# A mixture-of-experts layer: six experts' weights are split in the experts' stage, in an order worked out on the chip, with slots of 256 and of 128 rows

**Profile.** How to read it: one execution, slowest core, us unless ns; L and a number is a source line. 1 busy time by engine, 2 the same in 40 slices (tenths; PEclk the granted TensorE clock), 3 DMA queues, 4 the chain that set the end, 5 groups by cost and what they waited for, 6 DMA issues and landing times. The chain is left out here.

```text
span 1092.1 us, 30100 instructions
## 1 busy us (share of the span) xinstructions
PE 925.8 (85%) x9792; PEld 676.3 (62%) x9793; DVE 704.0 (64%) x2190; ACT 541.6 (50%) x1031; POOL 599.2 (55%) x643
## 2 busy tenths in 40 slices
PE   1798854899998989988997129999999999999995
PEld 0334321456655655665564118989898989898984
DVE  7888874788888798888883115545454545454542
ACT  2556550477776767777776114434343434343431
POOL 7444310255576656666667522666666666666653
PEclk9887785799999999999998559999999999999998
DMA  7799963122234332333211022332323232323222
GB/s 229 246 306 313 317 216 94 50 69 72 78 78 72 77 76 70 77 75 78 68 36 35 21 78 23 46 55 43 53 43 53 43 53 43 53 43 53 44 45 29
DMA packets 110869, 97.06 MB, mean 89 GB/s; under 512 B 24666, under 2 KB 104666, under 8 KB 110621
## 3 DMA queue, kind: packets, MB, share of 16 engines
q1 hardware_dynamic: 92014, 70.50, 23.4%
q0 software_dynamic: 18752, 25.25, 13.1%
HBM read 59.33 MB, written 36.51 MB: 88 GB/s over the span
## 5 line engine op out<-in xcount | busy, mean ns | idle before, releaser
L925 DVE CUSTOM_DVE_ANT_0 junk<-psum,masks 128x384 bf16<-128x384 f32 (+1 forms) x512 | 260.0, 538 | 63.2 <-PE psum L1087 46.2
L887 ACT ACTIVATE probs<-psum 128x768 f32<-128x768 f32 (+1 forms) x256 | 200.7, 785 | 128.4 <-PE psum L1105 126.1
L1369 ACT ACTIVATE gel<-psum,b_col 128x256 f32<-128x256 f32 x312 | 131.0, 471 | 254.5 <-PE psum L1506 254.4
L1345 POOL DMA_INDIRECT out<-y,dst_row x78 | 158.4, 2030 | 157.3 <-DVE y L1456 138.6
L1506 PE MATMUL psum<-xT_e,w 128*128 128x256 f16 x1872 | 212.3, 274 | 2.8 <-ACT xT_e L1360 2.8
L1521 PE MATMUL psum<-w,h 128*128 x1872 | 210.6, 273 | 0.0
L1087 PE MATMUL psum<-ks,qz 112*128 112x384 f16 (+2 forms) x576 | 171.2, 317 | 41.6 <-DMA ks<-valid_row 23.0
L1506 PEld LDWEIGHTS psum<-xT_e,w 128*128 x1872 | 183.7, 98 | 25.3 <-issue 3.2
L1521 PEld LDWEIGHTS psum<-w,h 128*128 128x128 f16 x1872 | 181.6, 98 | 20.4
L815 POOL TENSOR_SCALAR_AFFINE_SELECT probs<-probs 128x512 f32<-128x512 f32 x120 | 76.7, 639 | 126.5 <-ACT probs L887 126.0
L1337 POOL DMA_INDIRECT xin<-x_rows,src_row x78 | 103.5, 1327 | 39.3 <-issue 23.5
(11 more groups left out here) (147 smaller groups left out, 1070.7 us busy)
## 6 DMA issues: line engine op xcount, KB each, us to landing
w_in<-w SPq DMA_DIRECT2D x32, 512.0 KB, 5.8
v_rows<-v_t SPq DMA_DIRECT2D x8, 544.0 KB
vs<-v_rows SPq DMA_DIRECT2D x16, 272.0 KB, 4.3
pe_xs<-pe_tab SPq DMA_DIRECT2D x32, 128.0 KB, 6.5
h_rows<-h_t SPq DMA_DIRECT2D x32, 128.0 KB, 5.8
q_stack<-qk SPq DMA_DIRECT2D x32, 128.0 KB, 2.5
k_stack<-qk SPq DMA_DIRECT2D x32, 128.0 KB, 2.6
ks<-k_stack SPq DMA_DIRECT2D x32, 128.0 KB, 2.8
```

The lines of the kernel that those rows point to most:

```text
L887: a_.activation(probs[:, p % 4, 0:n, :, :].rearrange("p j a t -> p (j a t)"), flat_pt(p)[:, 0:n * TWO], ACT.Exp, scale=SCALE).then_inc(s_e ...
L925: v_.tensor_tensor_reduce(out=junk[:, s % 2, 0:width], in0=psum[:, s % 2, 0:width], in1=masks[:, at:at + width], scale=1.0, scalar=-3.0e38 ...
L1345: nc.gpsimd.indirect_dma_start(k.out, bass.IndirectOffsetOnAxis(dst_row[:, u, h:h + 1], 0), y[:, u, h, :], None, compute_op=ALU.add).then_ ...
L1369: nc.scalar.activation(gel[:, u % 2, f, :], psum[:, bank, at:at + SLOT], ACT.Gelu_apprx_tanh, bias=k.b1_col[:, bass.ds(e * FC + f, 1)], sc ...
```

**Old kernel.**

| | us |
|---|---|
| median of three runs | 1092.39 |
| profiled execution | 1093.84, its span 1092.1 |
| TensorE busy | 925.8 (85%) |
| VectorE busy | 704.0 (64%) |
| ScalarE busy | 541.6 (50%) |
| GpSimd busy | 599.2 (55%) |
| DMA, read and written | 59.33 MB and 36.51 MB |
| matmuls with W1 (L1506) / with W2 (L1521) | 212.3 / 210.6 |
| low parts of the weights (L409), VectorE | 37.1 |
| high parts of the weights (L364), ScalarE | 31.4 |

**Reference program.**

```python
h = emb_table[x] + positions
h = h + attention(layernorm(h), Wqkv, bqkv, Wout, bout)
z = layernorm(h)
gate = softmax(z @ Wg + bg)
top, idx = top_k(gate, 2)
top = top / (sum(top) + 1e-8)
for e in range(8):
    h = h + (gelu(z @ W1[e] + b1[e]) @ W2[e] + b2[e]) * weight_of(e, top, idx)
```

**Change tried.** The first stage keeps one row of weights per group: experts 0 and 1 only. The other six are loaded and split in the first six slots of the third stage, one expert in each, four rows a slot, in the order in which the slots need them (experts with no slot of 256 rows come last). VectorE works this order out. TensorE waits before each of the first slots until the weights that it needs are split.

The slots are now 28 of 256 rows and then 15 of 128 rows. A slot of 128 rows lays the high and low parts of its input side by side: one matmul of 256 columns with the high weights, one of 128 columns with the low weights; VectorE adds the two halves from PSUM, gelu reads the sum from SBUF, and ScalarE makes the high part of the hidden values. Its W1 is first copied within SBUF to a fixed place. The tables are made in 46 VectorE steps; lists are loaded after 15, the first slot's engines start after 29.

The result tile `y` has two buffers, not four, and the tables lie in the space of `gel`.

```diff
+CHUNKS = TOPK * TOKENS // P + E - 1
+BIG = (TOPK * TOKENS // P - E) // HALVES
+SMALL = CHUNKS - HALVES * BIG
+SLOTS = BIG + SMALL
+EARLY = GROUPS // WROWS
+LATE = E - EARLY
...
 # first stage, SyncE, ScalarE, VectorE
-                    if not is_last(i, r):
-                        load_weights(g + 1, (0, 1))
+                    if g + WROWS < GROUPS:
+                        load_weights(g + WROWS)
...
-                    if not is_last(i, r):
-                        load_weights(g + 1, (2, 3))
...
-                    for w in range(WROWS):
-
-                        act.wait_ge(s_w_in[w], (g + 2) * 16)
-                        src, dst = expert_row(g, w)
-                        a_.activation(dst(0), src, ACT.Copy, scale=WS).then_inc(s_w_hi, 1)
+                    act.wait_ge(s_w_in[g % WROWS], (g // WROWS + 2) * 16)
+                    src, dst = expert_row(g // WROWS, g % WROWS)
+                    a_.activation(dst(0), src, ACT.Copy, scale=WS).then_inc(s_w_hi, 1)
...
-                    for w in range(WROWS):
-                        dve.wait_ge(s_w_hi, (g + 1) * WROWS + w + 1)
-                        low_part(*expert_row(g, w))
+                    dve.wait_ge(s_w_hi, WROWS + g + 1)
+                    low_part(*expert_row(g // WROWS, g % WROWS))
...
 # experts' stage, SyncE
+            def load_rows(n):
+                e = late_expert(sp, n)
+                for r in range(WROWS):
+                    if n:
+                        sp.wait_ge(k.s_w_lo, SPLIT + (n - 1) * WROWS + r + 1)
+                    sp.dma_start(*row_of_weights(k.w1, k.w2, row_in, e, r)).then_inc(s_row[r], 16)
...
-            sp.wait_ge(s_tab, N_TABLE)
-            over_slots(sp, load)
+            sp.wait_ge(s_tab, N_BIG_TABLE)
+            for s in range(SLOTS):
+                load(s // RING, s % RING)
+                if s % RING == RING - 1 and s // RING < LATE:
+                    if s // RING == 0:
+                        sp.wait_ge(s_tab, N_ORDER)
+                    load_rows(s // RING)
+            sp.wait_ge(k.s_w_lo, ALL_SPLIT)
+            for s in range(BIG, SLOTS):
+                e = slot_entry(sp, 0, s)
+                if s >= BIG + 2:
+                    sp.wait_ge(s_h, (s - 1) * HB)
+                sp.dma_start(w1_here[:, s % 2, :], k.w1_16[:, bass.ds(e * (DC * 2 * F), DC * 2 * F)]).then_inc(s_here[s % 2], 16)
...
 # ScalarE
+            def rows_hi(n):
+                e = late_expert(act, n)
+                for r in range(WROWS):
+                    act.wait_ge(s_row[r], (n + 1) * 16)
+                    src, dst = split_row(k.w1_16, k.w2_16, row_in, e, r)
+                    nc.scalar.activation(dst(0), src, ACT.Copy, scale=WS).then_inc(k.s_w_hi, 1)
...
             def step(i, u):
                 s = i * RING + u
+                if is_late(i, u):
+                    rows_hi(s)
...
+                    if is_small(i):
+                        act.wait_ge(s_add, (s - BIG) * HB + f // PER_BANK + 1)
+                        dst, src = gel[:, u % 2, f, 0:P], gel[:, u % 2, f, P:SLOT]
...
+                    if is_small(i) and f % (FC // 2) == FC // 2 - 1:
+                        c = slice(f + 1 - FC // 2, f + 1)
+                        act.wait_ge(s_g, s * FC + f + 1)
+                        act.wait_ge(s_y, s - 1)
+                        nc.scalar.activation(h16[:, u % 2, 0, c, 0:P], gel[:, u % 2, c, 0:P], ACT.Copy, scale=HS).then_inc(s_hi_s, 1)
...
 # VectorE
+            def rows_lo(n):
+                e = late_expert(dve, n)
+                for r in range(WROWS):
+                    dve.wait_ge(k.s_w_hi, SPLIT + n * WROWS + r + 1)
+                    src, dst = split_row(k.w1_16, k.w2_16, row_in, e, r)
+                    v_.scalar_tensor_tensor(out=dst(1), in0=src, scalar=WS, in1=dst(0),
+                                            op0=ALU.mult, op1=ALU.subtract).then_inc(k.s_w_lo, 1)
...
+            def add_halves(i, u):
+
+                s = i * RING + u
+                for f in range(0, FC, PER_BANK):
+                    dve.wait_ge(s_h, s * HB + f // PER_BANK + 1)
+                    bank, at = hidden_bank(u, f)
+                    both = psum[:, bank, :].rearrange("p (f x t) -> p f t x", f=PER_BANK, x=2)
+                    v_.tensor_reduce(gel[:, u % 2, f:f + PER_BANK, P:SLOT], both, AX_X, ALU.add).then_inc(s_add, 1)
...
             def step(i, u):
+                if is_late(i, u):
+                    rows_lo(i * RING + u)
+                if is_small(i):
+                    add_halves(i, u)
                 split(i, u)
                 targets(i, u)
                 if not is_first(i, u):
                     weigh(*before(i, u))
 
-            slot_table()
+            big_table()
+            assert made[0] == N_BIG_TABLE
+            order_table()
+            assert made[0] == N_ORDER
+            small_table()
+            assert made[0] == N_TABLE
...
 # TensorE
+            def weights_split(i, u):
+
+                s = i * RING + u
+                if is_late(i, u):
+                    pe.wait_ge(k.s_w_lo, pe.value_load(k.slot_tab[0:1, 2, s:s + 1], min_val=SPLIT, max_val=ALL_SPLIT))
+                elif isinstance(s, int) and s == LATE:
+                    pe.wait_ge(k.s_w_lo, ALL_SPLIT)
...
             def hidden(i, u, e):
                 s = i * RING + u
+                weights_split(i, u)
                 pe.wait_ge(s_xT, s + 1)
+                if is_small(i):
+                    pe.wait_ge(s_here[u % 2], ((s - BIG) // 2 + 1) * 16)
...
+                        if is_small(i):
+                            w = [w1_here[:, u % 2, (c * 2 + wl) * F + f * P:(c * 2 + wl) * F + (f + 1) * P] for wl in two]
+                            both = xT[:, u % 2, :, :].rearrange("p c t -> p (c t)")[:, c * SLOT:(c + 1) * SLOT]
+                            nc.tensor.matmul(psum[:, bank, at:at + SLOT], w[0], both, start=(c == 0), stop=False)
+                            last = nc.tensor.matmul(psum[:, bank, at:at + P], w[1], both[:, 0:P], start=False, stop=(c == DC - 1))
...
```

More of the change, by code:

```diff
@@ L207, in load_positions, with load_weights @@
                         sp.dma_start(pe_xs[:, r, u, :], pe_tab[bass.ds(((i * 2 + r) * GROUP + u) * P, P), :]).then_inc(s_pe[r][u], 16)
[L209 to L218, removed]
+                def load_weights(n):
+                    e, r = n // WROWS, n % WROWS
+                    sp.wait_ge(s_w_hi, n + 1)
+                    sp.wait_ge(s_w_lo, n + 1)
+                    sp.dma_start(*row_of_weights(w1, w2, w_in, e, r)).then_inc(s_w_in[r], 16)
                 def store_h(i, r):
@@ L263, in _ @@
                 store_h(0, 0)
-                load_weights(0, range(WROWS))
+                for n in range(WROWS):
+                    load_weights(n)
                 group_turns(sp, step)
@@ L532, in __init__, with row_of_weights, split_row @@
         self.x_rows = x_rows
+        self.w1 = w1
+        self.w2 = w2
+        self.order_tab = order_tab
+        self.s_w_hi = s_w_hi
+        self.s_w_lo = s_w_lo
+def row_of_weights(w1, w2, into, e, r):
+    if r < 2:
+        return into[:, r, :], w1[bass.ds(e * D + r * P, P), :]
+    src = w2[bass.ds(e * F + (r - 2) * 4 * P, 4 * P), :].rearrange("(c p) n -> p c n", p=P)
+    return into[:, r, :].rearrange("p (c n) -> p c n", c=4), src
+def split_row(w1_16, w2_16, row, e, r):
+    if r < 2:
+        return row[:, r, :], lambda hl: w1_16[:, bass.ds(e * (DC * 2 * F) + (r * 2 + hl) * F, F)]
+    src = row[:, r, :].rearrange("p (c n) -> p c n", c=4)
+    at = e * (FC * 2 * D) + (r - 2) * (4 * 2 * D)
+    return src, lambda hl: w2_16[:, bass.ds(at, 8 * D)].rearrange("p (c h n) -> p c h n", c=4, h=2)[:, :, hl, :]
 def split_bias(dve, v_, row, tmp, out3, scale, sel, step, done):
@@ L1264, in experts @@
         s_yo = [sem(f"y_added_to_output{r}") for r in two]
-        MOVED = HALVES * 16
+        s_row = [sem(f"weight_row_loaded{r}") for r in range(WROWS)]
+        s_here = [sem(f"first_weights_copied{r}") for r in two]
         block = ph.enter_context(nc.Block())
@@ L1270, in slot_entry, with is_small, halves_of, rows_of @@
             top = (E - 1, E * REGION)[which]
+            if isinstance(s, int) and s == BIG:
+                eng.wait_ge(s_tab, N_TABLE)
             return eng.value_load(k.slot_tab[0:1, which, bass.ds(s, 1)], min_val=0, max_val=top)
+        def is_small(i):
+            return isinstance(i, int) and i >= BIG_TURNS
+        def halves_of(i):
+            return range(1 if is_small(i) else HALVES)
+        def rows_of(i):
+            return P if is_small(i) else SLOT
+        def halves_before(s):
+            return BIG + s if isinstance(s, int) and s > BIG else s * HALVES
+        def moved(n, bigs):
+            return (bigs + n if isinstance(n, int) and n > bigs else n * HALVES) * 16
         def over_slots(eng, step):
-            for u in range(RING):
-                step(0, u)
-            with eng.Fori(1, SLOTS // RING) as i:
+            for s in range(2 * RING):
```

(127 more changed lines are left out.)

144 lines of the change are left out of this document (81 added, 63 removed).

**Effect.** Change in run time: -2.9%.

The kernel after the change takes 1061.34 us (median of four runs, 1059.47 to 1065.56), the kernel before 1093.29 us in the same runs: a ratio of 0.9712 with a 95% interval of 0.9679 to 0.9744. That is 32 us less, where 46 were forecast. The profiled executions have spans of 1060.2 and 1092.1 us.

The account below looks back on a forecast made before the run. VectorE was taken to pace the first stage and TensorE, never waiting, the experts' stage. From 1092.4 us, minus 22 (first stage), minus 32 (slots), plus 4 (tables), plus 4 (weight splitting) gave 1046 us, range 1031 to 1064.

Parts of the forecast that it names:

- 22, 32 and 8: Whole kernel: 22 us less in the first stage, 32 us less from halved slots, 4 and 4 us added in experts' stage.
- the 8: Experts' stage: first slot starts some 4 us later, and six slots that also split weight rows cost 4 us.
- the step: First stage: VectorE sets the pace and gives back 3.5 us a group; 22 us counted for the stage.
- The worry that TensorE's clock would hold this stage: First stage: TensorE, 25.07 of 30 us busy at granted clock 0.84, may hold the time; 22 us counted, not 28.
- The 4 us counted for that: Six slots that also split four weight rows each: about 4.6 us more on VectorE per slot, counted as 4 us.
- the term that failed: Experts' stage: 15 half-column slots at 5.9 us each with 28 at 10.93 us give 394.5 us, 32 us less.
- its way to a slower kernel: Small slots chain-bound at 9.5 us, six slots 6 us longer waiting for weights: ends at 1,128 us; chance of slower 0.04.
- the longer tables: Start of experts' stage: tables grow from 18 to 46 VectorE steps, about 7 us; first slot some 4 us later.

**Why the forecast of 46 us came out at 32.**

**The main causes.** The kernel went from 1093.29 to 1061.34 us. It gains 23.7 us in the first stage, where VectorE makes three low parts fewer per group of tokens, 1.2 us each (a weight is kept as two float16 numbers, a high part made by ScalarE and the rest, the low part, made by VectorE). It gains 16.4 us in the slots of 128 rows at the end, on which TensorE has half the columns of a slot of 256 rows; a slot is a block of rows of one expert. It loses 8.2 us at the start and in the slots of 256 rows of the experts' stage. The forecast counted 22, 32 and 8. So the gap lies in one term, the slots of 128 rows: there VectorE and ScalarE wait for each other in turn, and that chain, not TensorE, sets the time. That the 8 came out is luck: its two parts were counted at 4 and 4 and measured 6.3 and 1.9 us.

**First stage: the step held.** It said that VectorE paces this stage, so three fewer low parts per group would give about 22 us. The pace went from 17.09 to 13.52 us per group, and 23.7 us were gained. That VectorE's work alone is enough for the old pace was shown by giving VectorE three more low parts of 1.2 us per group while the loads stayed few: a group took 17.13 us again and the kernel 1084.85 us, at a DMA share of 0.65 where the old kernel had 0.95. So DMA did not set the old pace, but it stood close behind: at the 340 GB/s of its fastest 15 us there, the 5.2 MB that a group moved before would take about 15 us. By this estimate 13.52 us also needed the loads to go, as the change had it; the old loads with the smaller work on VectorE were not run.

The worry that TensorE's clock would hold this stage did not come true. Before, TensorE idled 4.79 us ahead of every second group's transposes; after, it waits 1.43 us. TensorE's timeline before:

```profile
85.29 1.86 PE L446 MATMUL psum<-ident,x 128*128 128x128 f16 x16 [4.79 <-DVE x L405]
```

TensorE's timeline after:

```profile
88.10 1.31 PE L439 MATMUL psum<-ident,x 128*128 128x128 f16 x16 [1.43 <-DVE x L399]
```

The granted clock between 90 and 120 us is 0.84 before, 1.00 after, and 0.77 with the three low parts put back: in these three runs it was low when VectorE's work kept the group at 17.1 us, and full when it did not. The Trainium skill, TensorE: Matmul & The Clock Gate, Part 1, says that the clock is set by how busy the array is and knows two levels, 1.2 and 2.4 GHz; by that a mean of 0.84 is a mixture of both. The traces agree: before the change, the granted clock is 0.50 between 620 and 640 us, where TensorE did nothing, and 1.00 between 680 and 800 us, where it never idled.

**Slots of 256 rows: held.** From the first to the last of the 28 they take 294.93 us, against 293.06 before, with 24 rows of weights split beside the first six of them. The 4 us counted for that were 1.9.

**Slots of 128 rows: the term that failed.** "For the longer chain through VectorE (adding halves) and ScalarE I count 5.9 us" took the chain as mostly hidden behind TensorE, as in the slots of 256 rows. The slots took 7.17 us each; 14 steps at 1.27 us too much are 17.8 us, of which an end shorter by 2.2 us than counted gives some back. Not all of this is the chain's. Counted between VectorE's sums, the first step took 8.10 us, as TensorE still works on the outputs of the last slot of 256 rows in it; a late one took 9.31; and the last eleven took 6.86 us each, 0.96 us more than counted. The prediction had the mechanism as its way to a slower kernel, these slots bound by that chain at 9.5 us; it came, at a smaller size. TensorE's columns per slot were halved, but the fixed order on VectorE was not shortened: it may not add the next slot's halves before it has made this slot's low part, which waits for ScalarE's high part, and weighed the slot before (scaled its outputs by the gate's weights). ScalarE's gelu waits for those halves. So one slot's chain runs end to end ahead of the next one's, 6.70 us in one turn read link by link, in which TensorE waited 1.26 us for ScalarE's copy of the next slot's transposed input.

It was shown by changing only VectorE's order. With GpSimd's gathers issued ahead of its additions to the output, TensorE's waits for gathered rows fell from 3.6 to 0.9 us, and the time did not move beyond its scatter (1060.76 us, 6.75 us from slot to slot). With each slot of 128 rows also weighed one slot later, the step from slot to slot fell to 6.07 us and the kernel to 1053.28 us. Without any weight loads in the experts' stage the step stayed (6.92 us against 6.86, late steps left out).

**The start of the experts' stage: right direction, wrong reason.** The prediction gave 4 us to the longer tables, in which VectorE works out the slots. The measured 6.3 us are 2.0 us for the tables (seen with the weights left in the first stage, where the first hidden layer comes 17.15 us after the tables' first step, against 15.14 before) and 4.3 us for something not counted: the first weight loads are issued before the first slot's gather, whose rows then take 6.20 us to arrive; without these loads they took 1.98. SyncE issues the loads and GpSimd the gather. The Trainium skill, DMA: Bandwidth & Descriptors, section "Issuing engines are not separate DMA queues", says that transfers started by either run on the same 16 DMA engines and interleave; the two arrival times agree.

**The two parts of the change.** With the slots and tables alone the kernel takes 1080.23 us, 13 us less than before; moving the six experts' weights on top of that brings the other 19 us (1061.34 us).

**What stays open.** The late start of the fourth slot of 128 rows (9.31 us from the third slot's sums to its own, behind a gather that landed late) was read from the trace and not tried by itself. The steps alternate between some 6.7 and 7.2 us, and why the longer ones are longer was not found. How much the copies of W1 disturb other transfers was not isolated: leaving them out also put W1's address in a register, and the kernel took 1079.07 us. No run moved ScalarE's copy, at which the chain closes once the weighing is moved.

**What to carry to other kernels.**

When slots of work are halved, work out on paper whether the longest loop between the engines is halved too: write down in what order each engine's program does its steps and add the durations around the loop between engines, not engine by engine. An engine that is 65% busy (VectorE, 26.14 of the 40 us from 960 to 1000 us) can set the pace if its next useful step stands behind one that waits for another engine; a step that nobody waits for soon, like the weighing here, can go one turn later. A busy share near one does not say that DMA sets the pace (0.95 here), but it may say that DMA would be next. And a transfer moved off a crowded stage may land in front of the first small transfer of the next one, 4.3 us here.

**What the runs showed of the hardware that was not expected.**

A matmul whose weights are addressed by a register started 0.12 us after the one before it, whether that had 256 or 128 columns; with fixed addresses the distances were 0.11 and 0.05 us. With W1 read by register in the 15 slots of 128 rows, their spacing was 8.06 us and the kernel took 1079.07 us, against 6.86 us and 1061.34 us with the copies of 1 MB per slot to a fixed place; so, taken together with what they load on the DMA, the copies earn about 18 us. For slots of 256 rows, whose matmuls all have 256 columns, the register costs nearly nothing: 48 of them take 5.40 us, 0.11 us each.
